# Two cross attentions with experts between them: heads in 32 partitions, keys loaded whole, and batch 1's second attention in two halves

## What was changed

The heads of x and ctx are laid out by the host so that a head has 32 partitions of its own: 16 of data, a 17th that is 0 in the queries and 1 in the keys, and 15 unused. x and ctx come in separate loads, twice as large together, and x once more as it is. The negated maxima are transposed into the queries' 17th row, so that the second score matmul adds them by itself; the bf16 parts, the selecting matmuls and the paired copies are gone. The same layout serves the second attention, after spreading its keys and queries. Work moves between engines: ScalarE scales the third projection of four of the eight experts and GpSimd multiplies these, GpSimd centers weights, ScalarE scales keys. The order of issue is new, and batch 1's second attention runs as two halves of eight heads. The diff, cut to its core:

```diff
-            sp.dma_start(xc[0][:, :, :], io["xc"][0]).then_inc(loaded[0], 16)
+            load_x(0)
+            load_keys(0)
             sp.dma_start(consts[:, :], io["consts"]).then_inc(c_in, 16)
...
+            def center_weights(n, w):                       # GpSimd; was VectorE
+                pool.wait_ge(mean_kept[n], 1)
+                P.tensor_tensor(w, w, w_means[n][:, :].unsqueeze(1).to_broadcast([128, C, D]), ALU.subtract)\
+                    .then_inc(w_centered[n], 1)
+            def hidden_late(b):                             # GpSimd
+                pool.wait_ge(silu_done, nth(silu_done, b, 2))
+                pool.wait_ge(third_kept, nth(third_kept, b, 4))
+                P.tensor_tensor(h_tok[b][:, 4:8, :], silu2[b][:, 4:8, :], third[b][:, :, :], ALU.mult)\
+                    .then_inc(hid_late, 1)
...
+            def scale_keys(b):                              # ScalarE; was VectorE
+                nc.scalar.activation(k_spread[b][:, :, 0:HD], heads(k_tok[b]), ACT.Identity, scale=rrms_k[b][:, :])\
+                    .then_inc(k_scaled, 1)
+            def keep_third(b):                              # ScalarE
+                act.wait_ge(squares_done, nth(squares_done, b, 1))
+                act.wait_ge(ups, nth(ups, b, 2))
+                for e in range(4):
+                    nc.scalar.activation(third[b][:, e, :], third_banks[1][:, e * HID:(e + 1) * HID], ACT.Identity,
+                                         scale=squared[b][:, 4 + e:5 + e]).then_inc(third_kept, 1)
...
             exp_first(1, 1, 0)
+            turned(x2nT, x2nT_out, x2nT_kept, 0)
             exp_first(1, 1, 1)
             exp_first(1, 1, 2)
             exp_first(1, 1, 3)
+            exp_gate(0)
+            tanh_shared(0)
+            keep_norm(0)
             raw_first(1)
-            turned(x2nT, x2nT_out, x2nT_kept, 0)
-            keep_norm(0)
-            exp_gate(0)
...
+            def add_maxima(b, j):                           # VectorE
+                dve.wait_ge(nm0T_out, nth(nm0T_out, b, j + 1))
+                at = q_pad[b][:, :, j * 128:(j + 1) * 128]
+                V.tensor_tensor(at, at, turned_banks[b][j][:, 0:D].rearrange("p (u m) -> p u m", u=C), ALU.add)\
+                    .then_inc(max_added, 1)
...
+            def invert_whole(b):
+                dve.wait_ge(den1, nth(den1, b, 2))
+                V.reciprocal(rec1[b][:, :], sc[0][:, 0:D]).then_inc(rec1_done, 2)
...
             shared_hidden(0)
-            hidden(0, 1)
...
-            max1_split(0, 0)
+            max_second(0, 3)
+            scale_queries(0)
             q_bias(1)
             q1_weigh(1)
-            pair_second_queries(1)
+            max_late(0, 0)
+            max_late(0, 1)
+            scale_queries_half(1, 0)
+            max_late(1, 0)
+            max_late(1, 1)
+            scale_queries_half(1, 1)
+            keep_maxima_half(1)
+            invert_whole(0)
+            divide_whole(0)
             invert_second(1, 0)
             invert_second(1, 1)
...
-            def again_max(b, i, g):
+            def products_of_rows(c, m, left, out, stationary):
+                for l in range(2):
+                    for r in range(PAIR):
+                        v, g, n = 2 * c + l, 2 * m + r, 2 * m + l
+                        lhs, rhs = (qT[1], kT[1]) if stationary == "queries" else (kT[1], qT[1])
+                        last = mm(second_banks[1][2 * c + r][:, n * S:(n + 1) * S], rows_of(lhs, g)[:, v, :],
+                                  rows_of(rhs, g)[:, v, :], start=True, stop=True)
...
-            keep_busy(9, sc[3])
+            keep_busy(7, sc[3])
             turn_context(0)
-            keep_busy(4, sc[3])
...
+            keys(0)
+            turn_norm('M', 0, x2nT_out)
+            keys(1)
+            gate(0)
             apply_first(1, 0)
             apply_first(1, 1)
...
             score_second(0)
...
+            turn_max_second(0)
+            turn_queries(1)
+            again_second(0)
+            score_late(0, 0)
+            score_late(0, 1)
+            keep_busy(1, gen[1])
+            score_late(1, 0)
+            apply_second(0, 0, 0)
+            score_late(1, 1)
+            turn_max_half(1, 0)
+            apply_second(0, 0, 1)
+            apply_second(0, 1, 0)
+            again_late(0, 0)
+            turn_max_half(1, 1)
+            apply_second(0, 1, 1)
+            again_late(0, 1)
+            again_late(1, 0)
+            again_late(1, 1)
+            apply_second(1, 0, 0)
+            apply_second(1, 0, 1)
+            apply_second(1, 1, 0)
+            apply_second(1, 1, 1)
+            output_whole(0)
             output(1, 0)
             output(1, 1)
```

More of the change, by code:

```diff
@@ L74, in build @@
         w2 = sb("w2", [128, E, D], bf16)
-        minus_half = sb("minus_half", [128, 1])
-        idle = sb("idle", [128, 512], bf16)
+        minus_half = sb("minus_half", [128, C])
+        idle = sb("idle", [128, 1], bf16)
         mean_of = sb("mean_of", [128, 128])
+        w_means = {n: sb(f"w_means{n}", [128, D]) for n in "QF"}
         warm = sb("warm", [128, 1], bf16)
-        xc = each("xc", [128, 2, D])
+        xp, q_pad = each("xp", [128, C, D]), each("q_pad", [128, C, D])
+        k_pad = each("k_pad", [128, C, D])
+        x_res = each("x_res", [128, D])
+        mean_neg, shift = each("mean_neg", [128, C]), each("shift", [128, C])
         stats = {s: each(f"stats{s}", [128, 6]) for s in "PMQF"}
[L83 to L92, removed]
+        mv = {s: each(f"mv{s}", [128, 2]) for s in "MQF"}
+        ve = {s: each(f"ve{s}", [128, 1]) for s in "MQF"}
+        rstd = {s: each(f"rstd{s}", [128, 1]) for s in "MQF"}
+        ve_p, rstd_p = each("ve_p", [128, C]), each("rstd_p", [128, C])
+        xn = {s: each(f"xn{s}", [128, D]) for s in "M"}
         ctxT = each("ctxT", [128, C, S])
@@ L106, in build @@
         x2nT = each("x2nT", [128, C, S])
+        rstd_neg, rstd_half, rstd_square = (each(n, [128, 1]) for n in ("rstd_neg", "rstd_half", "rstd_square"))
+        masked_r = each("masked_r", [128, E])
+        hs_tok = each("hs_tok", [128, S])
         ez, score, biased = each("ez", [128, E]), each("score", [128, E]), each("biased", [128, E])
@@ L111, in build @@
         x2nT_b = each("x2nT_b", [128, C, S], bf16)
-        half_score = each("half_score", [128, E])
         squared = each("squared", [128, E])
+        third = each("third", [128, 4, HID])
         th = each("th", [128, E, HID])
@@ L157, in build, with halves_of @@
         kv_banks = (sc[0], sc[1])
-        query_banks = ((gen[0], up[1]), (gen[1], sc[3]))
-        den_banks, out_banks = (up, (sc[2], sc[3])), (up, (sc[0], sc[1]))
-        second_banks = ((sc[0], sc[1], up[0], up[1]), (sc[2], sc[3], sc[0], sc[1]))
+        second_banks = ((sc[0], sc[1], up[0], up[1]), (sc[2], sc[3], sc[1], up[0]))
+        def halves_of(t):
+            return [t[:, n * S:(n + 1) * S] for n in range(2)]
+        dens = (halves_of(sc[0]), (sc[2][:, 0:S], sc[3][:, 0:S]))
+        products = (halves_of(gen[0]), (gen[1][:, 0:S], sc[1][:, 0:S]))
+        outs = (halves_of(sc[0]), (up[1][:, 0:S], up[0][:, 0:S]))
         c_in, kv_in, small_in, qof_in, rows_in = (sem(n) for n in ("c_in", "kv_in", "small_in", "qof_in", "rows_in"))
@@ L253, in build @@
         v_taken = event("v_taken")
-        ln_src = {"P": [xc[b][:, 0, :] for b in range(B)], "M": [t[:, :] for t in x1],
+        ln_src = {"M": [t[:, :] for t in x1],
                   "Q": [t[:, :] for t in x2], "F": [t[:, :] for t in x3]}
@@ L276, in _ @@
             sp.dma_start(ebias[:, :], io["e_b"].to_broadcast([128, E])).then_inc(small_in, 16)
+            for b in range(B):
+                sp.dma_start(x_res[b][:, :], io["x"][b]).then_inc(x_in[b], 16)
             load_rows(K_B, Q_B, kv_rows_in)
@@ L341, in mean_weights, with zeros, spread_zeros, spread_key_ones @@
                 P.memset(mean_of[:, :], 1.0 / D).then_inc(mean_of_set, 1)
[L343 to L346, removed]
+            def zeros(b):
+                P.memset(val1[b][:, :, :, 1:2, :], 0.0).then_inc(zeroed1, 1)
+            def spread_zeros(b):
+                P.memset(k_spread[b][:, :, :], 0.0).then_inc(spread_zeroed, 1)
+                P.memset(q_spread[b][:, :, :], 0.0).then_inc(spread_zeroed, 1)
+            def spread_key_ones(b):
+                pool.wait_ge(spread_zeroed, nth(spread_zeroed, b, 1))
+                P.memset(k_spread[b][:, :, HD:HD + 1], 1.0).then_inc(spread_ones, 1)
             def load_cast(w, name, done):
@@ L871, in linear, with from_context @@
                 return last
+            def from_context(out, b, w):
+                for c in range(C):
+                    last = mm(out, ctxT[b][:, c, :], w[:, c, :], start=c == 0, stop=c == C - 1)
+                return last
             def weight_means(n, w, bank, free, at):
@@ L930, in busy_for_scores @@
-            def busy_for_scores(b, j, g):
-                pe.wait_ge(max0, nth(max0, b - 1 + j, g + 1))
```

(242 more changed lines are left out.)

716 lines of the change are left out of this document (302 added, 414 removed).

## What the kernel has to compute

```python
def first_attention(q, k, v):          # 8 heads of 16 rows; q, k, v are 128 x 256, a head is a slice of the 128 rows
    sm = softmax(einsum('bdm,bdn->bmn', qh, kh) / 4)               # 256 x 256 for each head
    return einsum('bmn,bcn->bcm', sm, vh)

def moe(x):                            # 8 experts, the best 2 of each token
    scores = sigmoid(x @ gate.T)
    sel = top_k(scores + expert_bias, 2)
    out = (silu(x @ shared_w1.T) * (x @ shared_w3.T)) @ shared_w2.T
    # each chosen expert, on x times its score, in bf16: (silu(xb @ w1[e].T) * (xb @ w3[e].T)) @ w2[e].T is added
    return out

def second_attention(x, context):      # context has 128 rows, so only the image branch has keys
    q = rms_norm(x @ q_w.T + q_b, norm_q_w)                        # 16 heads of 16 columns
    k = rms_norm(context @ k_img_w.T + k_img_b, norm_k_img_w)
    v = context @ v_img_w.T + v_img_b
    return softmax_attention(q, k, v) @ o_w.T + o_b                # scale 1/4, 128 x 128 for each head

x = x + first_attention(layernorm(x), ctx, ctx)
x = x + moe(layernorm(x))
x = x + second_attention(layernorm(x), ctx)
x = x + layernorm(x) @ (weight * scale_weight[:, None]).T + bias
```

## Baseline

| | before |
|---|---|
| median of 3 runs | 73.95 us (73.88 to 74.36) |
| the profiled execution | 73.62 us, span of its slowest core 71.8 us |
| TensorE busy | 63.6 us (88%), 621 matmuls |
| VectorE busy | 51.6 us (72%), 152 instructions |
| ScalarE busy | 34.5 us (48%), 89 instructions |
| GpSimd busy | 16.5 us (23%), 45 instructions |
| chain that ended last | VectorE 38%, TensorE 33%, ScalarE 10%, issue 10% |
| DMA | 5.34 MB |

### One profiled run, no edit

How to read it: one execution, slowest core, us unless ns; L and a number is a source line. 1 busy time by engine, 2 the same in 40 slices (tenths; PEclk the granted TensorE clock), 3 DMA queues, 4 the chain that set the end, 5 groups by cost and what they waited for, 6 DMA issues and landing times.

```text
span 71.8 us, 1673 instructions; the slowest of 8 cores (70.3 to 71.8 us)
## 1 busy us (share of the span) xinstructions
PE 63.6 (88%) x621; PEld 40.6 (57%) x621; DVE 51.6 (72%) x152; ACT 34.5 (48%) x89; POOL 16.5 (23%) x45
## 2 busy tenths in 40 slices
PE   3997999599999999999999938999997999998840
PEld 1343333365444468759765815668565976785830
DVE  4454999999133527999989999338976599588750
ACT  0089450498749836186836587302169206802200
POOL 2044970000000130029801703004030000071910
PEclk9999999999999999999999999559999999999999
DMA  0928823999999993000000000000000000000022
GB/s 0 264 84 198 214 70 129 205 180 169 160 167 240 359 218 116 14 0 5 0 0 0 0 0 0 0 9 0 0 0 0 0 9 0 0 9 0 5 73 78
DMA packets 2169, 5.34 MB, mean 74 GB/s; under 512 B 368, under 2 KB 880, under 8 KB 2160
## 3 DMA queue, kind: packets, MB, share of 16 engines
q1 hardware_dynamic: 1728, 3.65, 17.4%
q0 software_dynamic: 432, 1.57, 13.8%
HBM read 6.54 MB, written 0.26 MB: 95 GB/s over the span
## 4 chain that ended last, share of the span: by engine, by line
DVE 38%; PE 33%; ACT 10%; issue 10%; DMA 4%; SPq 1%; DVEq 0%; ACTq 0%
DVE nmax L615 7%; DVE h_tok L694 6%; ACT probs L441 5%; DVE nmax L728 5%; PE gen L987 4%; DMA consts<-in_consts 4%; PE sc L926 4%; PE sc L1098 3%; DVE rec L743 3%; PE gen L1059 2%; DVE probs L762 2%; PE gen L1053 2%; DVE silu L685 2%; PE up L1154 2%; ACT probs L475 1%
## 5 line engine op out<-in xcount | busy, mean ns | idle before, releaser
L615 DVE TENSOR_REDUCE nmax<-sc 128x2 f32<-128x512 f32 x12 | 7.4, 682 | 1.1 <-PE sc L926 1.1
L886 PE MATMUL sc<-idle 128*128 128x512 bf16 (+1 forms) x17 | 6.0, 471 | 1.2 <-DVE idle L572 1.2
L926 PE MATMUL sc<-k_pair,xnP 32*128 32x512 f32 x24 | 5.9, 630 | 0.4 <-ACT k_pair L399 0.4
L728 DVE TENSOR_REDUCE nmax<-sc 128x4 f32<-128x512 f32 x6 | 3.9, 685 | 1.7 <-PE sc L1098 1.5
L295 POOL TENSOR_SCALAR veM<-mvM 128x1 f32<-128x1 f32 x2 | 0.4, 188 | 20.5 <-DVE mvM L557 20.5
L987 PE MATMUL gen<-probs,val 128*32 128x256 f32 x64 | 4.3, 385 | 0.2 <-ACT probs L441 0.2
L870 PE MATMUL sc<-kvw,ctxT 128*128 128x256 f32 x16 | 4.3, 391 | 0.0
L962 PE MATMUL up<-q_pair,xc 32*128 32x512 f32 x12 | 3.8, 620 | 0.0
L441 ACT ACTIVATE probs<-sc 128x512 f32<-128x512 f32 x6 | 3.3, 614 | 1.1 <-PE sc L973 1.1
L886 PEld LDWEIGHTS sc<-idle 128*128 128x128 bf16 x17 | 1.9, 117 | 3.4 <-issue 1.9
L332 POOL TENSOR_TENSOR probs<-x,rows 128x256 f32<-128x256 f32 x2 | 1.5, 726 | 10.0 <-DVE x L755 10.0
(11 more groups left out here) (200 smaller groups left out, 169.9 us busy)
## 6 DMA issues: line engine op xcount, KB each, us to landing
w<-in_w POOLq DMA_DIRECT2D x3, 512.0 KB, 11.3
qof<-in_qof SPq DMA_DIRECT2D x1, 768.0 KB, 9.3
rows<-in_rows SPq DMA_DIRECT2D x1, 768.0 KB, 11.2
xc<-in_xc SPq DMA_DIRECT2D x2, 256.0 KB, 2.9
kvw<-in_kvw SPq DMA_DIRECT2D x1, 512.0 KB, 4.7
small<-in_small SPq DMA_DIRECT2D x1, 264.0 KB, 5.0
rows<-in_rows SPq DMA_DIRECT2D x1, 256.0 KB, 7.3
out_y<-probs SPq DMA_DIRECT2D x2, 128.0 KB, 1.8
```

The costliest lines, as they stand in the source:

```text
L615: V.tensor_reduce(nmax0[b][:, j, PAIR * g:PAIR * g + PAIR], score_banks[b][j][g][:, :].rearrange("m (p n) -> m p n", p=PAIR), AX.X, ALU.ma ...
L728: V.tensor_reduce(nmax1[b][:, 4 * r:4 * r + 4], second_banks[b][r][:, :].rearrange("p (h n) -> p h n", h=4), AX.X, ALU.max, negate=True).t ...
L886: mm(out[:, 0:columns], idle[:, 0:128], idle[:, 0:columns], start=True, stop=True)
L926: mm(score_banks[b][j][g][:, :], pair_rows(xn["P"][b], g)[:, j * 128:(j + 1) * 128], pair_rows(k_pair[b], g)[:, :, :].rearrange("r p n -> ...
```

## A guess before measuring

Limits in turn: ScalarE's exponentials, VectorE in the experts (ScalarE after the change), a latency chain in the second attention. Gains of 2.6 + 2.0 = 4.6 us, less 0.6 for new waits, gave 70.0 us, range 67.5 to 72.6.

## On the chip

Change in run time: +22.8%.

| | before | after |
|---|---|---|
| median | 73.91 us (72.91 to 74.36, 4 runs) | 89.87 us (89.01 to 90.01, 4 runs) |
| ratio after to before | | 1.228, 95% interval 1.219 to 1.237 |
| the profiled execution | 73.62 us, span of its slowest core 71.8 us | 90.01 us, span of its slowest core 88.2 us |
| spans of the cores | 70.3 to 71.8 us | 78.7 to 88.2 us |

What follows compares the result with a forecast made beforehand.

Steps and rivals of the forecast that it cites:

- First step: First attention: ScalarE's exponentials still end near 25 us, so the gate's exponential follows at about 25.3, 3 us earlier.
- Second step: Experts: VectorE sheds some 3 us, ScalarE gains about 5 and becomes the limit; second scores at 45.3, gain 2.6 us.
- Third step: Second attention: without split maxima and selecting matmuls, batch 1's halves overlapping, 17.2 us from scores to division shrink by about 2.
- The opposite case: Slower, 75.0 us, chance 0.07: ScalarE's and GpSimd's work delays second scores past 48 us while batch 1's halves queue.

## Afterwards

### Why the prediction was wrong

**The main cause.** The changed kernel took 89.87 us against 73.91 because TensorE ran at 1.2 GHz instead of 2.4: in the first attention on all eight cores (on three but for 3.4 us early on), through the score matmuls (queries times keys) and into the products with the values behind them, and in the second attention on six cores, the slowest among them. The change slices a head as 17 of its 32 partitions. Widening this slice to all 32, with zeros and with no other edit, brought 78.88 us; 13 idle matmuls at the start instead of 7, alone, 88.27; both 75.98. So two edits that change no result and remove no work give back 13.9 of the 16.0 us lost, 11.0 of them by the rows alone. The durations of matmuls that neither edit touches show the level: the 32 products of the first attention with the values took 3.64 us on six cores of the changed kernel (3.18 and 3.27 on the others), and 1.93 or 1.94 on seven cores with both edits (2.08 on the eighth). A group of 8 such products in the second attention took 0.65 us where the clock was lost and 0.40 where it was kept. In the profiled runs with 17 rows in the second attention 19 of 24 cores lost the clock there; with 32 rows none of 16 did. How the rows of a tile come to matter for the clock stays open.

**The step that failed first** is a term that the prediction put at nothing without a word: it took the durations of the kernel before for matmuls that would run at another clock. Its sum, a gain of 4.0 us, counted instructions, waits and busy time, and said nothing of the idle matmuls that went (13 to 7 at the start) or of rows per tile. The time by stage shows what this cost. In the changed kernel's slowest core, against a core at the full clock of the kernel with both edits, the exponential of the experts' gate comes at 38.4 instead of 28.2 us (+10.2), the second scores 19.0 us after that in both (0), and the end 30.8 instead of 24.9 us after those (+5.9). The experts' stage, bound by VectorE, ScalarE and GpSimd, did not lose anything.

The low level itself is in the Trainium skill, "TensorE: Matmul & The Clock Gate", section "What's actually happening": the throttled clock is the default, and activity releases it. The opening agrees with the first half: the 7 idle matmuls of 512 columns start 0.43 us apart, which is 1.2 GHz. With 17 rows TensorE was busy for 97% of the 16 us from 10 to 26 us (core 7) and stayed at 0.50; as far as busy time counts as activity, the measurement differs from the Trainium skill here, and the measurement decides.

**First step: the gate's exponential at 25.3 us, 3 us earlier.** Wrong even at the full clock: with both edits it came at 28.18, as before (28.32). The forecast let ScalarE's exponentials "still end near 25"; they ended at 28.2. ScalarE's timeline with both edits, core 0 (start us, us, line, operation, tiles, shapes, count, idle time before and what ended it):

```profile
20.39 0.59 ACT L541 COPY raw<-gen 128x512 f32<-128x512 f32 x1 [1.19 <-PE gen L1092]
22.77 2.06 ACT L535 ACTIVATE probs<-sc 128x512 f32<-128x512 f32 x4 [1.80 <-PE sc L1079]
...
26.35 0.37 ACT L501 COPY x2nT<-gen 128x256 f32<-128x256 f32 x1 [1.02 <-PE gen L981]
...
27.11 1.09 ACT L535 ACTIVATE probs<-sc 128x512 f32<-128x512 f32 x2
28.18 0.27 ACT L546 ACTIVATE ez<-gen,rstd_neg 128x8 f32<-128x8 f32 x1
```

ScalarE, which this stage was to be bound by, idles 1.19 + 1.80 + 1.02 = 4.0 us between its exponentials (1.3 us in the kernel before, core 5): it waits for batch 0's value products, for batch 1's scores, which TensorE takes up only after those, and for the transposed norm that now stands in the middle of its list. Only the work put between the exponentials was counted, not the waits that come with it. That these waits, and not something else, keep the exponential late was read off the trace and not tested by a run.

**Second step: 20.0 us from gate to second scores, ScalarE the limit.** Nearly right in size (19.0 us), but no gain: a core of the kernel before at the full clock took 18.1 (28.3 to 46.4 us). All engines in that stretch (busy time of TensorE, weight loads, VectorE, ScalarE, GpSimd, then clock, DMA, GB/s), with both edits, core 0:

```profile
28.20:47.10 18.90, 16.97 (x129) 11.60 (x123) 15.22 (x52) 15.62 (x52) 10.19 (x17) 1.00 0.20 76
```

and before, core 4:

```profile
28.30:46.40 18.10, 16.40 (x105) 11.68 (x104) 16.48 (x62) 11.03 (x37) 5.75 (x10) 1.00 0.02 6
```

VectorE lost 1.3 us, where the forecast had some 3, and ScalarE and GpSimd gained 4.6 and 4.4 (forecast for ScalarE: about 5). Of the difference on VectorE, 1.1 us is one small instruction on the chain, the squares of batch 1's chosen scores: 1.27 us, where batch 0's took 0.17. On all eight cores it coincides with a weight centering that the change gave to GpSimd. Timelines of VectorE and GpSimd with both edits, core 0:

```profile
39.04 1.27 DVE L766 SCALAR_TENSOR_TENSOR squared<-masked_r 128x8 f32<-128x8 f32 x1
```

```profile
39.01 1.27 POOL L385 TENSOR_TENSOR qof<-qof,w_meansQ 128x512 f32<-128x512 f32 x1 [1.83 <-ACT w_meansQ L560]
```

That VectorE waits there for GpSimd is read from this coincidence and was not tested; 1.1 us is more than the whole 0.9 us by which the stage is longer than before. ScalarE is 83% full, not the limit by itself; the chain passes from engine to engine, and GpSimd stands on it. From the chain with both edits, core 0:

```profile
35.20 1.23 POOL h_tok L391
...
36.51 0.24 POOL rstd_neg L346
36.77 0.28 ACT ez L546
...
43.59 1.28 POOL h_tok L391
```

The product of four experts takes 1.28 us on GpSimd where VectorE had 4 x 0.34, and the multiples of the root that batch 1's gate exponential (36.77) needs are formed only behind batch 0's product.

**Third step: about 2 us from the halves of batch 1.** There was no such gain. With both edits 17.6 us lie between the second scores and batch 1's last division (47.16 to 64.80), against 17.2; what follows took 7.3 us (64.8 to 72.1), against 6.8. The forecast overlapped batch 1's halves with batch 0 and left out that batch 1's queries wait for TensorE and ScalarE's work on the weight means, 1.07 + 0.37 us in that chain, and that both batches now come to the end together. This too is read from the trace alone.

**The opposite case**, 75.0 us if ScalarE and GpSimd pushed the second scores past 48 us, had its sign right by luck and its cause wrong: with both edits these scores came at 47.2 us. That 75.0 is near the 75.98 of the kernel with both edits is luck as well, for it priced neither the clock nor the size of the loss.

### What to carry to other kernels

Before taking over matmul durations from a profile, ask whether the change alters what TensorE does before its clock rises: rows per tile, idle matmuls, gaps. If unused partitions of a tile hold zeros anyway, try to let the matmul take them in: here this was worth 11 us and cost no time (from the gate's exponential to the end, cores at the full clock took 43.8 us with 17 rows in the second attention and 43.7 to 43.9 with 32). Check a recorded clock against the duration of a group of matmuls that comes again. And when work moves off a bounding engine, sum the waits of the engine that receives it, not its busy time alone.

### What the runs showed of the hardware

- A TensorE busy 97% of 16 us stayed at a granted clock of 0.50 with score tiles of 17 rows. With 32 rows, 15 of them zeros in both operands, the durations of the score matmuls show the clock rising on all eight cores in the same stage, between 6 and 22 us.
- The fall is not certain: with 17 rows in the second attention alone, two of eight cores of one execution kept 1.00 and took 43.8 us from the gate's exponential to the end, the other six 49.7 to 49.9. Nor are 32 rows a safeguard: with these and the longer opening, two of eight cores still fell to the low level in the first attention, for 6.8 and 3.4 us.
- The clock's record can read 1.00 where the work runs at the low level: the same 32 matmuls took 3.64 us on a core recorded at 1.00 and on one at 0.50, and 1.93 us at the full clock.
- A VectorE instruction on 128 x 8 elements took 1.27 us instead of 0.17 on all eight cores where it started within 0.03 us of a GpSimd operation on 128 x 512 that took 1.27 us itself.
